# State-space stage: products of dt * x with B move from VectorE to TensorE, last states move to ScalarE, and a shorter series

**Trace summary.** One profiled execution on the slowest core, in us unless ns is written; L12 is line 12 of the kernel. 1 busy time (PEld: TensorE's weight loads), 2 busy tenths in 40 slices (PEclk: granted clock), 3 DMA queues, 4 the chain that ended last, 5 costly groups with the idle time before them and its releaser, 6 DMA issues. The chain is left out here.

```text
span 8533.0 us, 111300 instructions
## 1 busy us (share of the span) xinstructions
PE 5149.7 (60%) x16811; PEld 3338.8 (39%) x16812; DVE 5729.5 (67%) x11760; ACT 3559.6 (42%) x11038; POOL 5879.7 (69%) x5985
## 2 busy tenths in 40 slices
PE   0023245565576766577776975666667777577775
PEld 0021134444333323244444554444444544444443
DVE  9989744444699999866666754444566666665556
ACT  0001023333344444388887750000068888433333
POOL 4777777777688888577775117777657777377774
PEclk9999977777777777777777997778787777777776
DMA  1011133333200000144444013333344444344444
GB/s 32 1 17 36 53 98 105 105 105 105 74 10 14 10 10 10 34 133 132 133 132 113 28 36 105 105 105 105 94 122 133 132 133 132 93 132 131 130 130 116
DMA packets 384591, 730.80 MB, mean 86 GB/s; under 512 B 138209, under 2 KB 205682, under 8 KB 383794
## 3 DMA queue, kind: packets, MB, share of 16 engines
q0 software_dynamic: 254432, 564.71, 24.4%
q1 hardware_dynamic: 130002, 164.44, 6.7%
HBM read 671.95 MB, written 56.81 MB: 85 GB/s over the span
## 5 line engine op out<-in xcount | busy, mean ns | idle before, releaser
L730 POOL DMA_INDIRECT pass_g<-tab,pass_stage x3328 | 3166.9, 952 | 1097.8 <-issue 1009.8
L751 PE MATMUL pass_agg<-pass_msg,pass_oh 128*128 128x260 f32 (+2 forms) x6656 | 2505.9, 542 | 734.9 <-ACT pass_msg L692 408.7
L813 DVE TENSOR_TENSOR acc<-acc,pass_agg 128x260 f32 (+2 forms) x4160 | 1762.3, 424 | 1525.7 <-PE pass_agg L751 1083.4
L751 PEld LDWEIGHTS pass_agg<-pass_msg,pass_oh 128*128 128x128 f32 x6656 | 1698.3, 271 | 1418.3 <-ACT pass_msg L692 491.1
L692 ACT ACTIVATE pass_msg<-pass_g,pass_msg 128x64 f32<-128x64 f32 (+1 forms) x7488 | 1953.9, 351 | 10.2
L161 POOL DMA_INDIRECT by_dst<-mamba_spay,mamba_sidx x782 | 1004.8, 1285 | 255.4 <-issue 228.0
L730 POOL DMA_INDIRECT pass_g<-table,pass_stage x832 | 786.6, 945 | 269.3 <-issue 253.1
L199 POOL DMA_INDIRECT by_src<-place_spay,place_sidx x782 | 750.4, 960 | 310.4 <-issue 237.8
L739 PE MATMUL pass_ed<-pass_edb,pass_ohT 128*128 x2520 | 340.8, 185 | 783.1 <-issue 687.3
L751 PE MATMUL pass_agg<-pass_g,pass_oh 128*128 128x258 f32 x1664 | 558.5, 508 | 383.4 <-DMA pass_g<-tab,pass_stage 362.9
L1274 PE MATMUL mamba_pY<-mamba_hC,ident 128*128 128x448 f32 x896 | 541.6, 741 | 352.5 <-DVE mamba_hC L1564 352.2
(11 more groups left out here) (335 smaller groups left out, 6226.5 us busy)
## 6 DMA issues: line engine op xcount, KB each, us to landing
pass_row<-local_rows SPq DMA_DIRECT2D x318, 256.0 KB
pass_g<-tab,pass_stage POOLq DMA_INDIRECT x3328
pass_g<-table,pass_stage POOLq DMA_INDIRECT x832
tab<-acc SPq DMA_DIRECT2D x14, 910.0 KB
by_src<-place_spay,place_sidx POOLq DMA_INDIRECT x782, 2.1
by_dst<-mamba_spay,mamba_sidx POOLq DMA_INDIRECT x782
tab<-acc SPq DMA_DIRECT2D x7, 899.5 KB
place_x_in<-in_x_dram SPq DMA_DIRECT2D x7, 896.0 KB, 5.0
```

Of the source, the lines that this page charges most:

```text
L730: pool.indirect_dma_start(out=g[:, k, j, 0:gw], out_offset=None, in_=table, in_offset=bass.IndirectOffsetOnAxis(ap=stage[:, k, j:j + 1], a ...
L751: pe.matmul(p_agg[j % 4][:, 0:mw], oh[:, k, j, :], msg[:, k % MD, j, 0:mw], start=True, stop=True).then_inc(agg, 1)
L813: dve.tensor_tensor(acc[:, tid, 0:mw], acc[:, tid, 0:mw], p_agg[j % 4][:, 0:mw], ALU.add).then_inc(added, 1)
```

**Timings so far.**

| what | value |
|---|---|
| time, median of 3 runs | 8537.33 us (8528.69 to 8538.47) |
| profiled execution, time / span | 8534.71 / 8533.0 us, granted clock 0.795 |
| busy over the whole span | PE 5149.7, VectorE 5729.5, ScalarE 3559.6, GpSimd 5879.7 us |
| first and last scan of the stage | start at 2290.8 and 3566.4 us, 448 scans |
| one state of the last chunk (nothing to prepare) | 4.28 us from scan to scan |
| GpSimd's scatter, first and last transfer | 2240.2 and 3537.6 us, median 962 ns, longest 3197 ns |

**Task.**

```python
dt = softplus(dbc[:, :DT_RANK] @ dt_proj_w.T + dt_proj_b)
Bm, Cm = dbc[:, 16:32], dbc[:, 32:48]            # 16 states
A = -exp(A_log)
dA  = exp(dt[:, :, None] * A)
dBx = (dt * xc)[:, :, None] * Bm[:, None, :]
def step(h, t):
    h = dA_t * h + dBx_t
    return (h, h @ C_t)
_, y = lax.scan(step, zeros, (dA, dBx, Cm))
y = y + xc * D_param
y = y * silu(z)
return y @ out_proj_w.T
```

**Change tried.** dB is no longer made on VectorE. Once per chunk TensorE turns dt * x (time on partitions, four blocks of 112 columns), ScalarE copies it out, and for each state ScalarE builds four diagonal matrices 112 x 112 from B's column; TensorE multiplies each turned block by its diagonal matrix, four products for each half, into the new banks pD. The scan reads dB from pD. pB and its spreading product are gone. xc * D is added by one more product per half into pY with a diagonal matrix of D (`through`), so that the finish is one product with z. The last column of h is copied by ScalarE, and h is double buffered. The series has three fused terms with other coefficients after a first one on ScalarE in place of five. Projections of z wait for less.

```diff
+ATANH = (0.33333208, 0.20010764, 0.14000903, 0.14005993)
-        dB, h = st.sb("dB", [P, KD, TS]), st.sb("h", [P, KD, TS])
+        h = st.sb("h", [P, 2, KD, TS])
+        turned_dtx = st.sb("turned_dtx", [TR, 2, SUB, D])
+        b_cols, diag = st.sb("b_cols", [TR, 2, SUB, NSTATE]), st.sb("diag", [TR, 2, SUB, TR])
...
 # TensorE
                 def spread_state(g, n, par):
-                    for i, bank in enumerate((pB, pC)):
-                        pe.matmul(bank[n % 2][:, 0:TS], sel[:, i * NSTATE + n, :], terms[:, par, :], start=True, stop=True).then_inc(spread, 1)
+                    pe.matmul(pC[n % 2][:, 0:TS], sel[:, NSTATE + n, :], terms[:, par, :], start=True, stop=True).then_inc(spread, 1)
+                def input_state(g, n, par, k):
+                    pe.wait_ge(diag_set, g + 1)
+                    for s in range(SUB):
+                        last = pe.matmul(pD[k][:, s * TR:(s + 1) * TR], turned_dtx[:, par, s, k * P:(k + 1) * P], diag[:, n % 2, s, :], start=True, stop=True)
+                    last.then_inc(dB_made, 1)
...
+                        if n == 0:
+                            pe.matmul(pY[k][:, 0:TS], through[:, k, :], xc[:, par, k, :], start=True, stop=False)
...
+                    for s in range(SUB):
+                        for k in range(KD):
+                            last = pe.matmul(pW[1][0:TR, TS + s * NSTATE:TS + (s + 1) * NSTATE], xc[:, par, k, s * TR:(s + 1) * TR],
+                                             xp_w[:, k, RANK:RANK + NSTATE], start=k == 0, stop=k == KD - 1)
...
+                def turn_dtx(j, par):
+                    pe.wait_ge(prep.sem, prep.after(j, "dtx"))
+                    for s in range(SUB):
+                        for k in range(KD):
+                            last = pe.transpose(pW[s // 2][0:TR, (s % 2) * D + k * P:(s % 2) * D + (k + 1) * P], dtx[:, par, k, s * TR:(s + 1) * TR], ident[:, :])
+                    last.then_inc(dtx_turned, 1)
...
-                        add_state(g, n)
+                        if n + 1 == NSTATE:
+                            add_state(g, n, par)
+                            if ahead:
+                                pe.wait_ge(dtx_set, i * 2 + 4)
+                        if ahead:
+                            for k in range(KD):
+                                pe.wait_ge(state.sem, state_at(g, f"scan{k}"))
+                                input_state(g + 1, (n + 1) % NSTATE, par if n + 1 < NSTATE else 1 - par, k)
+                        if n + 1 < NSTATE:
+                            add_state(g, n, par)
...
 # ScalarE
+                def diagonals(i, g, n, par, free=True):
+                    act.wait_ge(b_set, i + 1)
+                    if free:
+                        act.wait_ge(dB_made, (g - 1) * KD)
+                    for s in range(SUB):
+                        last = act.activation(diag[:, n % 2, s, :], ident[0:TR, 0:TR], ACT.Copy, scale=b_cols[:, par, s, n:n + 1])
+                    last.then_inc(diag_set, 1)
+                def keep_last(g, n):
+                    act.wait_ge(state.sem, state_at(g, "scan1"))
+                    act.activation(last_h[:, :, n], h[:, n % 2, :, TS - 1], ACT.Copy).then_inc(last_set, 1)
...
 # VectorE
-                def inputs(g, n, par):
-                    dve.wait_ge(spread, g * 2 + 2)
-                    for k in range(KD):
-                        dve.tensor_tensor(dB[:, k, :], dtx[:, par, k, :], pB[n % 2][:, 0:TS], ALU.mult).then_inc(state.sem, 1)
...
                     for k in range(KD):
-                        dve.scalar_tensor_tensor(yT[:, k, :], xc[:, par, k, :], dpar[:, k:k + 1], pY[k][:, 0:TS], ALU.mult, ALU.add).then_inc(fin.sem, 1)
-                    dve.wait_ge(fin.sem, fin.after(i, "y1"))
-                    dve.tensor_tensor(yT[:, :, :], yT[:, :, :], z[:, par, :, :], ALU.mult).then_inc(fin.sem, 1)
+                        dve.tensor_tensor(yT[:, k, :], z[:, par, k, :], pY[k][:, 0:TS], ALU.mult).then_inc(fin.sem, 1)
...
-                            dve.wait_ge(state.sem, state_at(g - 1, f"dB{k}"))
+                            dve.wait_ge(dB_made, g * KD + (k + 1))
                             dve.wait_ge(dA_set, g * KD + (k + 1))
-                            dve.tensor_tensor_scan(h[:, k, :], dA[:, n % 2, k, :], dB[:, k, :], last_h[:, k, n:n + 1], ALU.mult, ALU.add
+                            if not (first and n < 2):
+                                dve.wait_ge(last_set, g - 1)
+                            dve.tensor_tensor_scan(h[:, n % 2, k, :], dA[:, n % 2, k, :], pD[k][:, 0:TS], last_h[:, k, n:n + 1], ALU.mult, ALU.add
                                                    ).then_inc(state.sem, 1)
...
-                        dve.tensor_copy(last_h[:, :, n], h[:, :, TS - 1]).then_inc(state.sem, 1)
```

More of the change, by code:

```diff
@@ L1174, in mamba @@
     NT, SUB, BC = NP // TS, TS // TR, 2 * NSTATE
-    setups = 11
+    setups = 13
     with Stage(nc, "mamba") as st:
@@ L1193, in mamba @@
         dA, hC = st.sb("dA", [P, 2, KD, TS]), st.sb("hC", [P, 2, KD, TS])
-        dB, h = st.sb("dB", [P, KD, TS]), st.sb("h", [P, KD, TS])
+        h = st.sb("h", [P, 2, KD, TS])
+        turned_dtx = st.sb("turned_dtx", [TR, 2, SUB, D])
+        b_cols, diag = st.sb("b_cols", [TR, 2, SUB, NSTATE]), st.sb("diag", [TR, 2, SUB, TR])
         last_h = st.sb("last_h", [P, KD, NSTATE])
+        through = st.sb("through", [P, KD, P])
         yT = st.sb("yT", [P, KD, TS])
@@ L1198, in mamba @@
         pW = [st.ps(f"pW{i}", [P, 512]) for i in range(2)]
-        pB, pC = ([st.ps(f"p{x}{i}", [P, 512]) for i in range(2)] for x in "BC")
+        pC, pD = ([st.ps(f"p{x}{i}", [P, 512]) for i in range(2)] for x in "CD")
         pY = [st.ps(f"pY{i}", [P, 512]) for i in range(2)]
@@ L1203, in mamba @@
                                 "y_made", "o_made", "o_set", "o_kept", "out_free"))
-        prep = Steps(st.sem("prep"), "c00 c01 c10 c11 c20 c21 c30 c31 tail xc z rest1 rest2 s s11 s9 s7 s5 s3 ln dt dtx")
+        prep = Steps(st.sem("prep"), "c00 c01 c10 c11 c20 c21 c30 c31 tail xc z rest1 rest2 s p2 p1 p0 ln dt dtx")
         acts = Steps(st.sem("acts"), "sT0 sT1 pre0 pre1 z0 z1 x_sig z_sig hi rank mid mid2 lo "
-                                     "dt_abs0 dt_abs1 dt_relu0 dt_relu1 u u_ln u_inv square s13")
-        state = Steps(st.sem("state"), "scan0 scan1 hC0 hC1 last dB0 dB1")
-        fin = Steps(st.sem("fin"), "y0 y1 y")
+                                     "dt_abs0 dt_abs1 dt_relu0 dt_relu1 u u_ln u_inv square p3")
+        state = Steps(st.sem("state"), "scan0 scan1 hC0 hC1")
+        fin = Steps(st.sem("fin"), "y0 y1")
+        last_set, z_made, b_set, dtx_turned, dtx_set, diag_set, dB_made = (
+            st.sem(x) for x in ("last_set", "z_made", "b_set", "dtx_turned", "dtx_set", "diag_set", "dB_made"))
         scatter = Scatter(st, e_dst, e_dst.weight, by_dst)
@@ L1216, in state_at @@
         def state_at(g, name):
-            return state.after(g, name) + KD
+            return state.after(g, name)
         def chunks(engine, chunk):
@@ L1265, in spread_state, with add_state @@
                 def spread_state(g, n, par):
-                    for i, bank in enumerate((pB, pC)):
-                        pe.matmul(bank[n % 2][:, 0:TS], sel[:, i * NSTATE + n, :], terms[:, par, :], start=True, stop=True).then_inc(spread, 1)
-                def add_state(g, n):
+                    pe.matmul(pC[n % 2][:, 0:TS], sel[:, NSTATE + n, :], terms[:, par, :], start=True, stop=True).then_inc(spread, 1)
[4 more added lines that the diff above has]
+                    last.then_inc(dB_made, 1)
+                def add_state(g, n, par):
                     for k in range(KD):
+                        if n == 0:
+                            pe.matmul(pY[k][:, 0:TS], through[:, k, :], xc[:, par, k, :], start=True, stop=False)
                         pe.wait_ge(state.sem, state_at(g, f"hC{k}"))
-                        pe.matmul(pY[k][:, 0:TS], ident[:, :], hC[:, n % 2, k, :], start=n == 0, stop=n == NSTATE - 1).then_inc(y_made, 1)
+                        pe.matmul(pY[k][:, 0:TS], ident[:, :], hC[:, n % 2, k, :], start=False, stop=n == NSTATE - 1).then_inc(y_made, 1)
                 def output(i):
-                    pe.wait_ge(fin.sem, fin.after(i, "y"))
+                    pe.wait_ge(fin.sem, fin.after(i, "y1"))
                     for s in range(SUB):
@@ L1289, in transposes, with project @@
                     last.then_inc(turned, 1)
-                def project(j, first):
-                    pe.wait_ge(acts.sem, acts.after(j, "sT1" if first == 0 else "pre1"))
-                    for m in range(2):
-                        for k in range(KD):
-                            last = pe.matmul(pW[m][:, 0:TS], in_w[:, k, (first + m) * P:(first + m + 1) * P], sT[:, k, :], start=k == 0, stop=k == KD - 1)
-                    last.then_inc(projected, 1)
+                def project(j, m, made):
```

(75 more changed lines are left out.)

**Effect.** Change in run time: +0.68%.

The changed kernel takes 8593.7 us (median of 4 runs, 8587.99 to 8597.45) against 8536.24 us before: ratio 1.0068, 95% interval 1.0052 to 1.0084, slower by 57 us. Nearly all of it lies in the state-space stage: of the 62.7 us between the two profiled executions (8534.71 and 8597.45 us), 59.3 lie between the first and the last scan (1275.6 us before, 1334.9 us after).

A forecast was written before the change was run, and what follows sets the result against it. TensorE and VectorE were to take turns as the limit of the state-space stage, at a clock of about 0.9: 88 us a chunk against about 93, 5 us x 14 = 70 us saved, giving 8467 us, range 8360 to 8600.

The forecast's parts named there:

- What VectorE saves: State-space stage: 21 us a chunk less on VectorE, 17 of them products with B, leaving 72 us a chunk.
- What TensorE pays: State-space stage: 3.5 us a state, 56 us a chunk, plus about 19 of projections and turns: 75 us at full clock.
- The sum of the two: State-space stage: TensorE and VectorE take turns as the limit, 88 us a chunk instead of about 93.
- a stall near its logarithm: ScalarE gains some 24 us of work and stalls the other engines near its logarithm; no size given for the stall.
- The way to the other side that was named: TensorE's granted clock stays at 0.77, needing 99 us plus waits a chunk: about 8630 us; slower overall had 0.28.
- The small parts: VectorE's other savings a chunk: copies of last states 1 us, two series terms 2 us, half the finish 1 us.
- GpSimd's scatter: Ends 30 us ahead of the stage and should speed up too; if not, the gain stops near 25 us.

**Why the prediction was wrong.**

The forecast was 8467 us, 70 us faster; the time came out 57 us slower.

**The main cause.** The changed kernel is slower because TensorE, now the busiest engine of the stage, waits about 9 us a chunk (448 nodes and 16 states; 14 chunks in all) for diagonal matrices that stand late in ScalarE's queue, behind the next chunk's activations and table loads. With the same work but the diagonals made one state earlier (four buffers instead of two) the kernel took 8507.15 us, 87 us less than the change and 0.32% less than before (interval 0.19 to 0.44%); TensorE's wait for them, 36.5 us in four chunks, was no longer among its waits. The move of the products with B did not pay even then: with them back on VectorE and all else as changed the kernel took 8498.23 us, 9 us less by the medians, with intervals of the ratios to before that overlap (0.9956 to 0.9981 and 0.9943 to 0.9972). TensorE alone had 83.7 us of work a chunk in the changed kernel, where the whole chunk took 92.7 us before.

**What VectorE saves: right.** 21 us a chunk were to go; VectorE's busy time fell from 87.8 to 67.4 us a chunk (351.3 and 269.5 us in four).

**What TensorE pays: right.** 75 us a chunk at full clock, at an expected clock of 0.9, is 83 us; measured were 334.8 us in four chunks, 83.7 us each, at a granted clock of 0.93, so the work was a little more than worked out and the clock a little higher. For a state of the last chunk, which prepares nothing, 3.5 us of TensorE had been worked out; it took 3.48 us (4.28 before), with TensorE busy 52.8 of 53 us.

**The sum of the two: wrong, and this is the step that failed.** TensorE and VectorE were to take turns as the limit, at 88 us a chunk, which beside TensorE's 83 us leaves 5 us for all its waits. It was 98.1 us, with 15 us of waits (9 for ScalarE's diagonals, 2.5 for products with C, 1.5 for the finish, the rest small). The 10 us in excess, over 13 chunks, are 130 us and turn the 70 us gain into the loss of 57. The forecast did name ScalarE's extra work and a stall near its logarithm, but gave it no price. A new link from ScalarE to TensorE to VectorE had been laid in series, where ScalarE's queue was already full of other work in the steps with a table load. The step with the logarithm held TensorE for 4.03 us and was followed by a stretch at half clock, where the sixteen records of a state's products with B took 3.76 us instead of 1.94; the step with a sigmoid held it for 3.06 us. With the diagonals made one state earlier the chunk took 91.0 us, so 3 us a chunk over the forecast are not explained by them.

**The way to the other side that was named did not come.** It was a granted clock that stays at 0.77, with 99 us of TensorE's work a chunk (75 / 0.77 is 97). The clock rose to 0.93, and the time was lost all the same.

**Two rivals to the main cause.** TensorE's load by itself: with bfloat16 operands, half the records, TensorE's busy time fell by 15.5 us a chunk and the chunk by only 5.6 us (8517.21 us); the rest turned into waits, and the granted clock fell from 0.93 to 0.85. So that load is part of the price, but not what decides alone. TensorE's order: with the B products ahead of the projections the kernel took 8705.47 us, since TensorE then met the late diagonals sooner and held up the projections behind them (60.7 us of waits for the diagonals in four chunks, instead of 36.5).

**The small parts were a gain, not a loss.** With the products with B alone put back on VectorE, and last states, series and finish left as changed, the kernel took 8498.23 us, ratio to before 0.9957 (0.9943 to 0.9972). Of the change, the move of the products with B is what costs, 95 us net. Making the diagonals once instead of for every state (which computes another scan) took 8479.19 us; doing that with bfloat16 operands as well, 8426.43 us, 85.1 us a chunk. Of those, VectorE still waits 14 us for TensorE; how much of that is TensorE's order and how much the hand-over between engines was not separated.

**GpSimd's scatter: right.** It was expected to speed up, as the scan no longer reads two operands from SBUF, and not to hold the end of the stage. A transfer took 1285 ns on average before and 1033 ns after. Its last transfer started at 3322.6 us, 309 us ahead of the last scan; before, the gap was 29 us.

**What to carry to other kernels.**

When work moves off the pacing engine, add up each engine's work and then follow one result through every queue that it now crosses: an engine that looks half idle (ScalarE, 62 of 98 us) can still deliver late in the steps where its queue holds table loads. Price that wait from the timeline, step by step, instead of a general allowance. And where a small new operand is made by an engine with bursts in its queue, give it one more buffer and make it a step earlier before changing anything else. Then compare with the kernel that leaves the work where it was: here the repaired move (8507.15 us) did not beat it (8498.23 us).

**What the runs showed of the hardware.**

Within this one stage TensorE's granted clock was the higher, the denser TensorE's work: 0.76 with 260 of 372 us busy before, 0.85 with 273 of 371 us (bfloat16), 0.93 with 335 of 394 us, 1.00 in the last chunk with 52.8 of 53 us. These are averages of its two levels, 1.2 and 2.4 GHz; after the 4.03 us in which TensorE waited for diagonals it was mostly at the lower one (0.52 over the next 4 us). The Trainium skill, page "TensorE: Matmul & The Clock Gate", section "Part 1: The HAM clock gate", says that the gate is set by how busy the engine has been recently. These rows agree. The denser work paid for a part of itself: the products that sum the states, the same 896 records in both kernels, kept TensorE busy 541.6 us before and 417.7 us after.

GpSimd's indirect transfers sped up though nothing of theirs was changed. The rows (before, after, and with the products with B back on VectorE):

```profile
L161 POOL DMA_INDIRECT by_dst<-mamba_spay,mamba_sidx x782 | 1004.8, 1285 | 255.4 <-issue 228.0
```

```profile
L162 POOL DMA_INDIRECT by_dst<-mamba_spay,mamba_sidx x782 | 808.2, 1033 | 255.5 <-issue 228.0
```

```profile
L162 POOL DMA_INDIRECT by_dst<-mamba_spay,mamba_sidx x782 | 952.7, 1218 | 255.4 <-issue 228.0
```

On average one takes 1285 and 1218 ns where the scan has both large operands in SBUF, and 1033 ns where one of them is in PSUM. Taken transfer by transfer, those that start while a scan runs took 1623 ns on average before (214 of them) and 1466 ns with the products with B back on VectorE (212), but 959 ns in the changed kernel (267). Those that start during a product with C, which reads one operand from PSUM, took 958 or 959 ns in all three. So it is the scan's second operand in SBUF that they run into. The Trainium skill, page "SBUF — State Buffer", section "SBUF: two separate sides", says that a VectorE instruction with two SBUF inputs takes the port pair that it shares with GpSimd, against a GpSimd instruction that reads SBUF, and that the later of the two is blocked. The times agree with that; that this lock is the reason is argued, as no run looked at the ports.
